# An expert slot table made by one-hot matmuls instead of indexed writes to memory

## The chip, the core and the metric

The kernel runs on one core of one Trainium2 chip. The metric is the time of one execution on the device in microseconds (us), lower being better. The engines are TensorE (PE in the profile, its weight loads PEld), VectorE (DVE), ScalarE (ACT), GpSimd (POOL) and SyncE (SP), which here only issues DMAs.

## What is computed

The input `x` has 1250 tokens of 1024 features. It is normalised; a graph convolution over 40000 weighted edges and a linear attention with 16 heads are computed from it and added to it. The sum is normalised again and goes through a mixture of 8 experts, whose result is added. Cut to what matters here:

```python
logits = h @ router_weight.T; probs = softmax(logits)          # h: 1250 x 1024, 8 experts
topk_probs, selected = top_k(probs, 2); topk_probs /= topk_probs.sum(-1)
# each token has 2 choices; within an expert the choices are ranked by weight, capacity 391
weight_order = argsort(-flat_weights, stable=True)
sort_order = weight_order[argsort(flat_experts[weight_order], stable=True)]
slot = arange(2500) - offsets[se]; keep = slot < 391
kept_w = where(keep, sw, 0) / token_sum_of_kept_weights
expert_inputs[se * 391 + slot] = h[st]                          # for kept choices
out[st] += ffn_e(expert_inputs)[se * 391 + slot] * kept_w
```

So for each expert a table is needed that says, for each of its slots, which token sits there and with what weight. This table is what the change makes in another way.

## The kernel before

The tokens are handled as 10 tiles of 125 (`NT`, `TT`). All engines have their program written out by hand, with semaphores between them; an engine's order is the order of its code. Normalisation, the graph's matrix, attention and the two dense projections come first (to about 890 us), then the aggregation over the graph with the residual, the second norm and the router's logits, tile by tile (to about 1024 us). Then comes the stage that the change touches:

1. **Routing.** VectorE takes the logits (L1083), gets probabilities with ScalarE's Exp (L599), the two choices, their weights `wk` and the tile `vo` (L1132). TensorE transposes `vo` in 30 pieces (L1461); ScalarE evacuates the first 16 into `vot` (L602), VectorE the rest (L1139).
2. **Ranking.** For each of 20 pairs of a tile i and a choice k, r = 2i + k, TensorE makes a row of all 1250 tokens in three matmuls (L1472), and `ranked(r)` on VectorE counts in two or three passes (L1151, L1154, L1156) how many choices come before each one of the tile (`counts`).
3. **Seating.** After r = 9 and after r = 19 `seated(h)` (L1160 to L1176) turns the counts of five tiles into `sidx`, the number of the slot, and `slots`, a record of token, token, weight and zero.
4. **Table.** GpSimd writes 20 times 125 records of 16 bytes to their slots in `tok_d` in DRAM, each time with one indirect DMA (L731), waits for all, and loads the table with one DMA into `places_tok` (L735): 98 partitions by 8 experts by 4 parts by 4 words. `tok_d` has been filled with blanks in the first microseconds (L679).
5. **Experts.** GpSimd gathers expert 0's rows of the normalised input with four indirect DMAs (L744, `rows`), then the four parts of its running sums (L750, `arow`). TensorE transposes the rows (L1482), ScalarE and VectorE split them into a high and a low half (`ex_hi` L617, `ex_lo` L1186), and `up(0)` begins. Every product is three matmuls (high by high, high by low, low by high: L1236 to L1238). In the loop over the experts the next expert's rows are gathered, transposed and split beside the matmuls of the present one.

The experts' weights come in 512 KB parts into `raw` (four parts of two blocks each), are copied to a high half by ScalarE (`s_hi`, L612) and to a low half by VectorE (`s_lo`, L1191). A part of `raw` is loaded anew by SP (L460) as soon as VectorE has made the low halves of what was in it. For expert 0 there are three such loads: `wpre`, `wgate`, `wpost`. On ScalarE all three high halves stand ahead of `ex_hi` of expert 0; on VectorE all three low halves stand behind the last `seated`, and ahead of `ex_lo` of expert 0:

```python
            moe_lo(0, 0, s0_hi, s0_lo)
            moe_lo(0, 1, s1_hi, s1_lo)
            moe_lo(0, 2, s2_hi, s2_lo)
            dve.wait_ge(tok_in, 16)
            ex_split_lo(0)
```

`steps.then(instruction)` makes an engine wait for its own instruction before it goes on.

Of the kernel before, what the change touches and what calls it, by code (L numbers as in the profile page):

```python
# [5 lines left out]
F32 = mybir.dt.float32  # L6
FR = mybir.dt.float32r
BF16 = mybir.dt.bfloat16
# [6 lines left out]
TT = 125  # L15
# [29 lines left out]
CONST = 11  # L45
NX = 8
HALF = NT // 2
# [43 lines left out]
def build(nc, x, edges_c, w_c, wmain, bqkv, bg, wr_t, wpre, wgate, wpost, out, debug=None):  # L91
    with ExitStack() as ctx:
# [145 lines left out]
        sidx = at(take(80), [TT, 2, NT], I32, "sidx")  # L238
        gidx = at(take(80), [TT, 2, NT], I32, "gidx")
        slots = at(take(320), [TT, 2, NT, 4], F32, "slots")  # L240
# [12 lines left out]
        blank = at(EBO, [CA, NX * 4, 4], I32, "blank")  # L253
# [10 lines left out]
        tok_d = dram("tok_d", [NX * CAPR, 4])  # L264
# [42 lines left out]
        tok_zero = sem("tok_zero")  # L307
# [42 lines left out]
        sidx_ok = sem("sidx_ok")  # L350
        kw_ok = sem("kw_ok")
        tok_st = sem("tok_st")
        tok_in = sem("tok_in")
# [24 lines left out]
        tok_v = tok_d.rearrange("(e p a) f -> p e (a f)", a=4, p=CA)  # L378
# [97 lines left out]
        def _(act):  # L476
# [27 lines left out]
            for cg in range(HG):  # L504
                act.wait_ge(bias_free, cg + 1)
                for k in range(2):
                    act.dma_start(bkv[:, k, :], bqkv[cg * SC + (k + 1) * D:cg * SC + (k + 1) * D + SC].partition_broadcast(TT)).then_inc(bias_in, 16)
                act.dma_start(bq[:, :], bqkv[cg * SC:(cg + 1) * SC].rearrange("(j p) -> p j", p=128),
                              allow_slow_non_contiguous=True).then_inc(bias_in, 16)
                if cg == 0:  # L510
                    act.wait_ge(tok_zero, 16)
# [88 lines left out]
            for k in range(2):  # L600
                act.wait_ge(vo_tr, k + 1)
                act.copy(vot[:, 8 * k:8 * k + 8, :].rearrange("p (b t) u -> p b (t u)", b=2),  # L602
                         P[0:RW, 2 * k:2 * k + 2, 0:4 * TT]).then_inc(vot_ok, 1)
# [16 lines left out]
            split_moe(0, 0, s0_hi)  # L620
            split_moe(0, 1, s1_hi)
            split_moe(0, 2, s2_hi)
            ex_split_hi(0)
# [22 lines left out]
        def _(pool):  # L646
            steps = Count(pool, pool_step)
            nc.gpsimd.memset(minus[:, :], -1.0).then_inc(const_ok, 1)
            steps.then(nc.gpsimd.memset(blank[:, :, :], 0))
            nc.gpsimd.memset(blank[:, :, 1:2], 100000).then_inc(const_ok, 1)  # L650
# [28 lines left out]
            pool.dma_start(tok_d.rearrange("(p n) f -> p (n f)", p=CA),  # L679
                           blank[:, :, :].rearrange("p n f -> p (n f)").bitcast(F32)).then_inc(tok_zero, 16)  # L680
# [40 lines left out]
            for f in range(2):  # L721
                nc.gpsimd.iota(slots[:, :, :, f:f + 1].bitcast(I32).rearrange("p k i o -> p k (i o)"), [[0, 2], [TT, NT]], base=0,
                               channel_multiplier=1).then_inc(const_ok, 1)
            nc.gpsimd.memset(slots[:, :, :, 3:4], 0.0).then_inc(const_ok, 1)
            pool.wait_ge(tok_zero, 16)
            pool.wait_ge(const_ok, CONST + 5)
            for i in range(NT):
                if i % HALF == 0:
                    pool.wait_ge(sidx_ok, i // HALF + 1)
                for k in range(2):  # L730
                    pool.indirect_dma_start(out=tok_d, out_offset=bass.IndirectOffsetOnAxis(ap=sidx[:, k, i:i + 1], axis=0),  # L731
                                            in_=slots[:, k, i, :], in_offset=None, bounds_check=NX * CAPR - 1,
                                            oob_is_err=False).then_inc(tok_st, 16)
            pool.wait_ge(tok_st, 16 * 2 * NT)
            pool.dma_start(places_tok[:, :, :, :].rearrange("p e a f -> p e (a f)"), tok_v).then_inc(tok_in, 16)  # L735
# [38 lines left out]
        def _(dve):  # L774
# [305 lines left out]

            s = small
# [40 lines left out]
            for k, cm in enumerate(("cm1", "cm2")):  # L1122
                v.tensor_copy(thr_hi[:, k, :], wk[:, k, :])
                v.tensor_scalar(ebase[:, k, :], s[cm][:, :], float(CAPR), float(CAPR * NX), ALU.mult, ALU.add)
                for r in (0, RW - NX):
                    ins = v.tensor_copy(vo[:, NT * (k + 1):NT * (k + 2), r:r + NX], s[("ohe1", "ohe2")[k]][:, :, :])
# [6 lines left out]
            steps.then(v.memset(counts[:, :, :, :], 0.0))  # L1133
            for k in range(2, 4):
# [25 lines left out]
            def seated(h):  # L1160

                t = slice(h * HALF, (h + 1) * HALF)
                dve.wait_ge(row_ok, 2 * HALF * (h + 1))
                steps.then(v.tensor_tensor(place[:, :, t], counts[:, 0, :, t], counts[:, 1, :, t], ALU.add))
                steps.then(v.tensor_tensor(place[:, :, t], place[:, :, t], counts[:, 2, :, t], ALU.add))
                steps.then(v.tensor_scalar(kept[:, :, t], place[:, :, t], float(CAP), None, ALU.is_lt))
                v.tensor_scalar(counts[:, 0, :, t], kept[:, :, t], -100000.0, 100000.0, ALU.mult, ALU.add)
                steps.then(v.scalar_tensor_tensor(out=place[:, :, t], in0=place[:, :, t], scalar=float(CAP), in1=ebase[:, :, t],
                                                  op0=ALU.min, op1=ALU.add))
                v.tensor_tensor(sidx[:, :, t], place[:, :, t], counts[:, 0, :, t], ALU.add)  # L1170
                steps.then(v.tensor_tensor(kept[:, :, t], kept[:, :, t], wk[:, :, t], ALU.mult))
                steps.then(v.tensor_tensor(s["den"][:, t], kept[:, 0, t], kept[:, 1, t], ALU.add))
                steps.then(v.tensor_scalar(s["den"][:, t], s["den"][:, t], EPS, None, ALU.max))
                steps.then(v.reciprocal(s["den"][:, t], s["den"][:, t]))
                v.tensor_tensor(slots[:, :, t, 2:3].rearrange("p k i o -> p k (i o)"), kept[:, :, t],
                                s["den"][:, None, t].broadcast_to([TT, 2, HALF]), ALU.mult).then_inc(sidx_ok, 1)  # L1176

            for r in range(2 * NT):
                ranked(r)
                if r % NT == NT - 1:  # L1180
                    seated(r // NT)

            def ex_split_lo(e1, chunks=range(HC)):
                for h in chunks:
                    dve.wait_ge(exh, e1 * 8 + (h + 1))
                    v.tensor_tensor(ex_lo[:, h, :], P[:, h % 2, 0:CAPR], ex_hi[:, h, :].bitcast(F32), ALU.subtract).then_inc(exl, 1)  # L1186

            def moe_lo(e, k, hi, lo, slots=range(8)):
                for q in slots:
                    dve.wait_ge(hi_ok, e * 24 + (MOE + 8 * k + q + 1))  # L1190
                    v.tensor_tensor(lo[:, q, :], raw[:, q, :], hi[:, q, :].bitcast(F32), ALU.subtract).then_inc(lo_ok, 1)  # L1191
# [282 lines left out]


# [90 lines left out]
```

## Time and profile before

| | |
|---|---|
| median of three runs | 1627.86 us (1626.81 to 1630.96) |
| the profiled execution | 1625.6 us, of it 1623.9 us span |
| mean granted TensorE clock | 0.935 |
| TensorE busy | 1387.7 us (85%) |
| VectorE busy | 942.0 us (58%) |
| ScalarE busy | 437.4 us (27%) |
| GpSimd busy | 645.0 us (40%) |

The span is the time between the first and the last thing that the profiler saw; times in the rows count from its start. Shares are means over stages that have different limits, so the stage around 1020 to 1130 us has to be read by itself.

### The profile page before, as it was taken

The page shows a single profiled execution, that of the slowest core. Times are in us where ns is not written, and L with a number is a line of the kernel's source. Part 1 is how long each engine was busy: PE and PEld are TensorE (multiplying, and loading weights), DVE is VectorE, ACT ScalarE, POOL GpSimd, SP SyncE. Part 2 cuts the span into 40 slices and gives each one's busy share as a digit, 9 for nine tenths or more (in the row PEclk, how much of TensorE's full clock was granted, in tenths as well). Part 3 has the DMA queues.
Part 4 walks back from the last instruction along what each step waited for, and adds up shares of the span by engine and source line. Part 5 has one row for each costly group of instructions (what it writes and reads, how often), then busy time and mean ns, then how long its engine had stood idle before and what let it go on. Part 6 is the DMA issues. An engine that isn't in the chain of part 4 may idle for free.

```text
span 1623.9 us, 22578 instructions
## 1 busy us (share of the span) xinstructions
PE 1387.7 (85%) x7584; PEld 1168.4 (72%) x7584; DVE 942.0 (58%) x1863; ACT 437.4 (27%) x871; POOL 645.0 (40%) x585
## 2 busy tenths in 40 slices
PE   1479999769998879999969999634999999999996
PEld 1357779757778857777747777423897897897894
DVE  7966555636655378888856455692436436436431
ACT  2112011202011225665540000211324324324320
POOL 3588888888888512222201111053021221221210
PEclk9999999979999889999989999555999999999998
DMA  4321121231121220000054433136275575575531
GB/s 136 78 67 16 41 54 19 34 83 15 42 55 18 56 85 21 20 20 20 21 159 124 138 112 114 65 93 185 65 209 172 144 205 182 147 203 187 148 105 34
DMA packets 71084, 149.94 MB, mean 92 GB/s; under 512 B 20410, under 2 KB 30818, under 8 KB 71009
## 3 DMA queue, kind: packets, MB, share of 16 engines
q1 hardware_dynamic: 45400, 108.64, 21.2%
q0 software_dynamic: 23600, 38.82, 11.4%
q10 hardware_dynamic: 2009, 1.51, 0.3%
q8 instruction: 45, 0.74, 0.2%
q14 instruction: 30, 0.25, 0.0%
HBM read 116.24 MB, written 34.91 MB: 93 GB/s over the span
## 4 chain that ended last, share of the span: by engine, by line
PE 74%; DVE 14%; DMA 5%; issue 4%; ACT 1%; POOL 1%; ACTq 0%; SPq 0%; POOLq 0%; DVEq 0%; PEldq 0%
PE P L1236 20%; PE P L1237 20%; PE P L1238 20%; PE P L1388 7%; PE P L1482 2%; PE P L1441 1%; DMA bq<-bqkv 1%; DMA yraw<-y_d 1%; DVE s_lo L830 1%; PE P L1301 1%; PE P L1380 1%; DVE hits L1156 1%; PE P L1315 1%; DMA attn_d<-sa 1%; PE P L1261 1%
## 5 line engine op out<-in xcount | busy, mean ns | idle before, releaser
L699 POOL DMA_INDIRECT rec_d<-rec_b,place_e x320 | 405.4, 1267 | 133.3 <-issue 133.3
L1236 PE MATMUL P<-s_hi,xt_hi 128*125 128x512 f32 x480 | 203.6, 424 | 3.9 <-DVE s_lo L830 3.9
L1237 PE MATMUL P<-s_lo,xt_hi 128*125 128x512 f32 x480 | 191.5, 399 | 0.0
L1238 PE MATMUL P<-s_hi,xt_lo 128*125 128x512 f32 x480 | 191.3, 399 | 0.0
L1236 PE MATMUL P<-ex_hi,s_hi 128*128 128x392 f32 x512 | 176.7, 345 | 5.1 <-PE P L1238 5.1
L1237 PE MATMUL P<-ex_lo,s_hi 128*128 128x392 f32 x512 | 175.2, 342 | 0.0
L766 POOL DMA_INDIRECT out<-arow,places_tok x32 | 41.6, 1299 | 335.1 <-DVE arow L1207 335.1
L1238 PE MATMUL P<-ex_hi,s_lo 128*128 128x392 f32 x512 | 174.6, 341 | 0.0
L708 POOL TENSOR_TENSOR mvt<-ohd,rl_b 128x252 f32<-128x252 bf16 x104 | 64.1, 616 | 197.6 <-DVE ohd L994 197.6
L1196 DVE TENSOR_TENSOR gf<-sg,P 128x392 f32<-128x392 f32 x32 | 18.0, 563 | 205.9 <-ACT sg L630 205.9
L612 ACT CAST s_hi<-raw 128x512 fp32r<-128x512 f32 x192 | 107.3, 621 | 78.6 <-DMA raw<-wgate 46.7
L1191 DVE TENSOR_TENSOR s_lo<-raw,s_hi 128x512 fp32r<-128x512 f32 x192 | 121.8, 688 | 4.1 <-ACT s_hi L612 4.0
L1388 PE MATMUL P<-mvt,ohs 128*125 128x128 f32 x832 | 117.9, 285 | 2.4 <-ACT mvt L538 0.2
L1238 PEld LDWEIGHTS P<-s_hi,xt_lo 128*125 128x125 f32 x480 | 90.5, 189 | 23.2
L1236 PEld LDWEIGHTS P<-s_hi,xt_hi 128*125 128x125 f32 x480 | 91.2, 190 | 20.7 <-DVE xt_lo L852 4.2
L1236 PE MATMUL P<-s_hi,g_hi 128*98 128x512 f32 x256 | 103.7, 405 | 0.3 <-PE P L1238 0.3
L1388 PEld LDWEIGHTS P<-mvt,ohs 128*125 128x125 f32 x832 | 99.5, 188 | 5.7 <-issue 0.9
L1237 PEld LDWEIGHTS P<-s_lo,xt_hi 128*125 128x125 f32 x480 | 91.1, 190 | 16.7
L1236 PEld LDWEIGHTS P<-ex_hi,s_hi 128*128 128x128 f32 x512 | 96.8, 189 | 8.3 <-issue 8.3
L1237 PE MATMUL P<-s_lo,g_hi 128*98 128x512 f32 x256 | 100.6, 393 | 0.0
L1238 PE MATMUL P<-s_hi,g_lo 128*98 128x512 f32 x256 | 100.4, 392 | 0.0
L538 ACT ACTIVATE mvt<-ohd,rl_b 128x126 f32<-128x126 bf16 x208 | 71.9, 393 | 97.7 <-DVE ohd L994 97.4
(246 smaller groups left out, 2750.0 us busy)
## 6 DMA issues: line engine op xcount, KB each, us to landing
raw<-wmain SPq DMA_DIRECT2D x32, 512.0 KB, 5.3
raw<-wpre SPq DMA_DIRECT2D x32, 512.0 KB, 5.3
raw<-wgate SPq DMA_DIRECT2D x32, 512.0 KB, 4.5
raw<-wpost SPq DMA_DIRECT2D x32, 512.0 KB, 4.8
rec_d<-rec_b,place_e POOLq DMA_INDIRECT x320, 2.6
attn_d<-sa SPq DMA_DIRECT2D x8, 625.0 KB
xin<-x SPq DMA_DIRECT2D x10, 448.0 KB
y_d<-ty SPq DMA_DIRECT2D x20, 224.0 KB
```

The lines of the kernel that those rows point to most:

```text
L538: act.activation(mvt[:, k % 2, c, 0:TT + 1], ohd[:, k % 2, c, 0:TT + 1], ACT.Copy, scale=rl_b[:, k * CG + c, 0:2].bitcast(F32)).then_inc(m ...
L612: act.copy(dst[:, s, :], raw[:, s, :]).then_inc(hi_ok, 1)
L699: pool.indirect_dma_start(out=rec_d, out_offset=bass.IndirectOffsetOnAxis(ap=place_e[:, k:k + 1], axis=0), in_=rec_b[:, k, :].bitcast(F32) ...
L708: nc.gpsimd.tensor_tensor(mvt[:, k % 2, 2:CG, 0:TT + 1], ohd[:, k % 2, 2:CG, 0:TT + 1], rl_b[:, k * CG + 2:(k + 1) * CG, 0:2].bitcast(F32) ...
L766: pool.indirect_dma_start(out=out, out_offset=place(e, a, 1), in_=arow[a][:, :], in_offset=None, bounds_check=T - 1, oob_is_err=False).the ...
L1191: v.tensor_tensor(lo[:, q, :], raw[:, q, :], hi[:, q, :].bitcast(F32), ALU.subtract).then_inc(lo_ok, 1)
L1196: v.tensor_tensor(gf[:, m % 2, :], sg[:, m % 2, :], P[:, 2 + m % 2, 0:CAPR], ALU.mult).then_inc(gf_ok, 1)
L1236: mm(out, lh, rh, start=first, stop=False)
L1237: mm(out, lh, rl_, start=False, stop=False)
L1238: return mm(out, ll, rh, start=False, stop=last)
L1388: ins = mm(flat[0:TT, low:][:, bass.ds(spot[c], 128)], ohs[:, p, c, :], mvt[:, p, c, :], start=False, stop=True, skip_group_check=True)
L1482: ins = nc.tensor.transpose(P[:, h % 2, a * CA:(a + 1) * CA], rows[:, a, h * 128:(h + 1) * 128], ident[0:CA, 0:CA])
```

## The change

- The indexed writes, the DRAM table `tok_d`, its blanks and its load are gone.
- A slot number is split into a level (0 to 97, the partition in `places_tok`) and a spot (expert by part, 32 of them). `seated` now makes, in bf16, a one-hot row of 98 for the level and one of 32 for the spot, and the latter times the token's two digits (partition, tile + 1). It is called after r = 15 for tiles 0 to 7 and after r = 19 for tiles 8 and 9.
- TensorE adds up 20 matmuls, level by (digit, spot), 98 by 64, in PSUM bank 6. Three VectorE instructions turn the result into the row number of the gathers, and two more into that of the later stores.
- The weights follow behind: VectorE normalises them, splits each in three bf16 parts, multiplies them with the spots (`weight_at`), and TensorE adds up 20 matmuls of 98 by 96 in bank 7. They are needed only with expert 0's results.
- Low halves of `wpre` for expert 0 (`moe_lo(0, 0)`) are moved on VectorE ahead of the evacuation of `vot`; on ScalarE the high halves (`split_moe(0, 0)`) are moved ahead of its part of that. `moe_lo(0, 1)` stands behind the making of the weights, and `moe_lo(0, 2)` and `split_moe(0, 2)` behind expert 0's `ex_lo` and `ex_hi`.

```diff
@@ ScalarE
-            for k in range(2):
-                act.wait_ge(vo_tr, k + 1)
-                act.copy(vot[...], P[...]).then_inc(vot_ok, 1)
             act.wait_ge(lg_evac, 1)
             split_moe(0, 0, s0_hi)
+            for k in range(2):
+                act.wait_ge(vo_tr, k + 1)
+                act.copy(vot[...], P[...]).then_inc(vot_ok, 1)
             split_moe(0, 1, s1_hi)
+            ex_split_hi(0)
             split_moe(0, 2, s2_hi)
-            ex_split_hi(0)
@@ GpSimd
-            for i in range(NT):
-                if i % HALF == 0:
-                    pool.wait_ge(sidx_ok, i // HALF + 1)
-                for k in range(2):
-                    pool.indirect_dma_start(out=tok_d, out_offset=bass.IndirectOffsetOnAxis(ap=sidx[:, k, i:i + 1], axis=0),
-                                            in_=slots[:, k, i, :], ...).then_inc(tok_st, 16)
-            pool.wait_ge(tok_st, 16 * 2 * NT)
-            pool.dma_start(places_tok[...], tok_v).then_inc(tok_in, 16)
...
             for c in range(2):
                 pool.wait_ge(x2_st[c], 32 * NT)
-            pool.wait_ge(tok_in, 16)
+            pool.wait_ge(place_in, 1)
             gather_rows(0)
             gather_sums(0)
+            pool.wait_ge(place_in, 2)
@@ VectorE
             steps.then(v.memset(counts[:, :, :, :], 0.0))
+            moe_lo(0, 0, s0_hi, s0_lo)
             for k in range(2, 4):
...
+            def seated(a, b):
+                t = slice(a, b)
+                steps.then(v.tensor_reduce(place[:, :, t], counts[:, :, :, t].rearrange("p c k i -> p k i c"), X, ALU.add))
+                steps.then(v.scalar_tensor_tensor(out=place[:, :, t], in0=place[:, :, t], scalar=float(CAP), in1=place[:, :, t],
+                                                  op0=ALU.is_ge, op1=ALU.add))
+                v.tensor_tensor(spot_e[:, :, t], place[:, :, t], ebase[:, :, t], ALU.add)
+                steps.then(v.tensor_scalar(level[:, :, t], place[:, :, t], 0.25, 0.625, ALU.mult, ALU.add))
+                steps.then(v.tensor_scalar(level[:, :, t], level[:, :, t], MAGIC, MAGIC, ALU.add, ALU.subtract))
+                v.tensor_tensor(oh_level[:, :, t, :], iota[...], level[...], ALU.is_equal)
+                steps.then(v.scalar_tensor_tensor(out=spot_e[:, :, t], in0=level[:, :, t], scalar=-4.0, in1=spot_e[:, :, t],
+                                                  op0=ALU.mult, op1=ALU.add))
+                steps.then(v.tensor_tensor(oh_spot[:, :, t, :], iota[...], spot_e[...], ALU.is_equal))
+                for f in range(2):
+                    ins = v.tensor_tensor(token_at[:, :, t, f, :], oh_spot[:, :, t, :], token[...], ALU.mult)
+                ins.then_inc(seat_ok, 1)
...
+            dve.wait_ge(found_mm, 1)
+            steps.then(v.tensor_scalar(found[:, 0, :], P[0:CA, 6, NX * 4:NX * 8], float(TT), -float(TT), ALU.mult, ALU.add))
+            steps.then(v.tensor_tensor(found[:, 1, :], P[0:CA, 6, 0:NX * 4], found[:, 0, :], ALU.add))
+            v.tensor_scalar(of_p[:, 0, :].bitcast(I32), found[:, 1, :], 0.0, None, ALU.max).then_inc(place_in, 1)
...
+            for f in range(3):
+                ins = v.tensor_tensor(weight_at[:, :, :, f, :], oh_spot[:, :, :, :], wpart[...], ALU.mult)
+            ins.then_inc(weight_ok, 1)
+            moe_lo(0, 1, s1_hi, s1_lo)
+            dve.wait_ge(found_mm, 2)
+            steps.then(v.tensor_reduce(of_p[:, 2, :], P[0:CA, 7, 0:NX * 12]..., X, ALU.add))
...
-            moe_lo(0, 0, s0_hi, s0_lo)
-            moe_lo(0, 1, s1_hi, s1_lo)
+            ex_split_lo(0)
             moe_lo(0, 2, s2_hi, s2_lo)
-            dve.wait_ge(tok_in, 16)
-            ex_split_lo(0)
@@ TensorE, behind the row matmuls
+            for n, (a, b) in enumerate(SEATS):
+                pe.wait_ge(seat_ok, n + 1)
+                for k in range(2):
+                    for i in range(a, b):
+                        ins = mm(P[0:CA, 6, 0:NX * 8], oh_level[:, k, i, :], token_at[:, k, i, :, :]..., ...)
+            ins.then_inc(found_mm, 1)
+            pe.wait_ge(weight_ok, 1)
+            for k in range(2):
+                for i in range(NT):
+                    ins = mm(P[0:CA, 7, 0:NX * 12], oh_level[:, k, i, :], weight_at[:, k, i, :, :]..., ...)
+            ins.then_inc(found_mm, 1)
```

## Rows read from the trace of the kernel before

**Rows 1.** Chain that ended last, 1120 to 1624 us: its shares by line

```profile
by line: PE P L1236 30.6%; PE P L1237 30.0%; PE P L1238 29.9%; PE P L1482 4.7%; issue 1.7%; DVE ex_lo L1186 0.3%; ACT ex_hi L617 0.2%; POOL out L766 0.2%; DVE arow L1207 0.2%; POOLq L766 0.0%
```

**Rows 2.** The same chain, 1079 to 1130 us: start, duration, what

```profile
1096.41 1.19 POOL tok_d L731
...
1097.90 4.22 DMA tok_d<-slots,sidx
1102.42 3.74 DMA places_tok<-tok_d
...
1107.19 0.38 POOL rows L744
...
1111.28 6.61 DMA rows<-h_d,places_tok
1117.93 0.93 PE P L1482 x4
```

**Rows 3.** Windows of 4 us: engines' busy time, granted clock, DMA share, GB/s

```profile
1114.00:1118.00 4.00, 0.07 (x1) 0.08 (x2) 0.00 (x0) 0.00 (x0) 3.02 (x3) 0.50 1.04 233
...
1126.00:1130.00 4.00, 4.00 (x14) 4.00 (x14) 0.87 (x2) 1.65 (x2) 2.70 (x3) 0.53 0.37 103
1130.00:1134.00 4.00, 4.00 (x25) 4.00 (x24) 0.00 (x0) 0.00 (x0) 1.41 (x2) 1.00 0.74 190
```

**Rows 4.** Timeline of VectorE around both calls of `seated`

```profile
1059.22 0.09 DVE L1156 DVE_READ_ACCUMULATOR hits<-P,thr,ones 125x1 f32 x1
...
1061.24 0.87 DVE L1151 SCALAR_TENSOR_TENSOR hits<-P,thr,ones 125x625 bf16<-125x625 f32 x1
...
1079.70 0.09 DVE L1156 DVE_READ_ACCUMULATOR hits<-P,thr,ones 125x1 f32 x1
...
1081.63 0.18 DVE L1175 TENSOR_TENSOR slots<-kept,den 125x10 f32<-125x10 f32 x1
```

**Rows 5.** VectorE instructions of 80, 3200 and 1000 elements a partition

```profile
1025.45 0.24 DVE L1098 TENSOR_TENSOR pr<-pr,den 125x80 f32<-125x80 f32 x1
...
L792 DVE TENSOR_TENSOR oh_s<-iota,tc x1: 3478/3478/3478, 19.6 to 19.6; 125x3200 bf16<-125x3200 f32 x1
...
L802 DVE TENSOR_TENSOR bkt_oh<-iotab,bkt x32: 1184/1192/1231, 36.9 to 490.3; 125x1000 bf16<-125x1000 bf16 x32
```

**Rows 6.** Timeline: groups of small matmuls on TensorE

```profile
26.63 2.86 PE L1252 MATMUL P<-oh_s,oh_d 125*80 125x80 bf16 x40 [26.63 <-DVE oh_d L792]
...
1032.70 5.77 PE L1461 MATMUL P<-ident,vo 125*40 125x125 f32 x30 [8.94 <-DVE vo L1132]
```

**Rows 7.** GpSimd's indexed writes: one, all 20, and the last ten grouped

```profile
1082.70 1.36 POOL L731 DMA_INDIRECT tok_d<-slots,sidx  x1 [5.63 <-DVE slots L1175]
...
L731 POOL DMA_INDIRECT tok_d<-slots,sidx x20: 1186/1191/1704, 1062.4 to 1097.9; - x20
...
L731 POOL DMA_INDIRECT tok_d<-slots,sidx x10 | 13.6, 1364 | 8.4 <-DVE slots L1175 5.6 <-issue 2.7
```

**Rows 8.** Timeline and DMA issues around routing, and the first low halves

```profile
1016.12 2.36 SPq L460 DMA_DIRECT2D raw<-wpre  x4
...
raw<-wpre SPq DMA_DIRECT2D x4, 512.0 KB, 6.3
...
1024.63 0.27 ACT L599 ACTIVATE pr<-pr 125x80 f32<-125x80 f32 x1 [3.14 <-DVE pr L1094]
...
1032.61 0.11 DVE L1133 MEMSET counts<- 125x60 f32 x1
...
1034.60 0.99 ACT L602 CAST vot<-P 40x1000 fp32r<-40x1000 f32 x1 [9.70 <-PE P L1461]
...
1037.15 4.26 ACT L612 CAST s_hi<-raw 128x512 fp32r<-128x512 f32 x8
1037.94 2.17 DVE L1139 CAST vot<-P 40x500 fp32r<-40x500 f32 x4 [5.22 <-PE P L1461]
...
1081.72 4.90 DVE L1191 TENSOR_TENSOR s_lo<-raw,s_hi 128x512 fp32r<-128x512 f32 x8
```

More of the change, by code:

```diff
@@ L237, in build @@
         io8 = at(take(32), [TT, NX], F32, "io8")
-        sidx = at(take(80), [TT, 2, NT], I32, "sidx")
-        gidx = at(take(80), [TT, 2, NT], I32, "gidx")
-        slots = at(take(320), [TT, 2, NT, 4], F32, "slots")
+        level = at(take(80), [TT, 2, NT], F32, "level")
+        spot_e = at(take(80), [TT, 2, NT], F32, "spot_e")
+        token = at(take(160), [TT, 2, 2, NT], F32, "token")
+        wpart = at(take(120), [TT, 3, 2, NT], BF16, "wpart")
+        found = at(take(384), [CA, 3, NX * 4], F32, "found")
+        oh_level = at(WR + 32768, [TT, 2, NT, CA], BF16, "oh_level")
+        oh_spot = at(WR + 36704, [TT, 2, NT, NX * 4], BF16, "oh_spot")
+        token_at = at(WR + 37984, [TT, 2, NT, 2, NX * 4], BF16, "token_at")
+        weight_at = at(WR + 40544, [TT, 2, NT, 3, NX * 4], BF16, "weight_at")
         places_tok = at(take(512), [CA, NX, 4, 4], F32, "places_tok")
@@ L349, in build @@
         row_ok = sem("row_ok")
[L350 to L353, printed above, removed]
+        seat_ok = sem("seat_ok")
+        weight_ok = sem("weight_ok")
+        found_mm = sem("found_mm")
+        place_in = sem("place_in")
         rows_in = sem("rows_in")
@@ L1078, in _, with ex_split_lo, moe_lo @@
                 residual(NT - 2 + c, c, NT - 1 + c, steps)
+            def ex_split_lo(e1, chunks=range(HC)):
+                for h in chunks:
+                    dve.wait_ge(exh, e1 * 8 + (h + 1))
+                    v.tensor_tensor(ex_lo[:, h, :], P[:, h % 2, 0:CAPR], ex_hi[:, h, :].bitcast(F32), ALU.subtract).then_inc(exl, 1)
+            def moe_lo(e, k, hi, lo, slots=range(8)):
+                for q in slots:
+                    dve.wait_ge(hi_ok, e * 24 + (MOE + 8 * k + q + 1))
+                    v.tensor_tensor(lo[:, q, :], raw[:, q, :], hi[:, q, :].bitcast(F32), ALU.subtract).then_inc(lo_ok, 1)
             s = small
@@ L1158, in ranked @@
                                        accum_out=counts[:, 2, k, i:i + 1]).then_inc(row_ok, 1)
[L1160 to L1176, printed above, removed]
@@ new lines, in seated @@
+            def seated(a, b):
[6 more added lines that the diff above has]
+                steps.then(v.tensor_scalar(level[:, :, t], level[:, :, t], MAGIC, MAGIC, ALU.add, ALU.subtract))
+                v.tensor_tensor(oh_level[:, :, t, :], iota[0:TT, None, None, 0:CA].broadcast_to([TT, 2, b - a, CA]),
+                                level[:, :, t, None].broadcast_to([TT, 2, b - a, CA]), ALU.is_equal)
+                steps.then(v.scalar_tensor_tensor(out=spot_e[:, :, t], in0=level[:, :, t], scalar=-4.0, in1=spot_e[:, :, t],
+                                                  op0=ALU.mult, op1=ALU.add))
+                steps.then(v.tensor_tensor(oh_spot[:, :, t, :], iota[0:TT, None, None, 0:NX * 4].broadcast_to([TT, 2, b - a, NX * 4]),
+                                           spot_e[:, :, t, None].broadcast_to([TT, 2, b - a, NX * 4]), ALU.is_equal))
+                for f in range(2):
+                    ins = v.tensor_tensor(token_at[:, :, t, f, :], oh_spot[:, :, t, :],
+                                          token[:, f, :, t, None].broadcast_to([TT, 2, b - a, NX * 4]), ALU.mult)
+                ins.then_inc(seat_ok, 1)
@@ L1178, in _ @@
             for r in range(2 * NT):
                 ranked(r)
[L1180 to L1191, printed above, removed]
+                for a, b in SEATS:
+                    if r == 2 * b - 1:
+                        dve.wait_ge(row_ok, r + 1)
+                        if a == 0:
+                            dve.wait_ge(const_ok, CONST + 4)
+                        seated(a, b)
@@ new lines, in _ @@
+            v.tensor_tensor(of_p[:, 1, :].bitcast(I32), found[:, 1, :], found[:, 2, :], ALU.add).then_inc(place_in, 1)
+            steps.then(v.tensor_scalar(kept[:, :, :], place[:, :, :], float(CAP), None, ALU.is_lt))
+            steps.then(v.tensor_tensor(kept[:, :, :], kept[:, :, :], wk[:, :, :], ALU.mult))
+            steps.then(v.tensor_tensor(s["den"][:, :], kept[:, 0, :], kept[:, 1, :], ALU.add))
+            steps.then(v.tensor_scalar(s["den"][:, :], s["den"][:, :], EPS, None, ALU.max))
@@ new lines, in _ @@
+            steps.then(v.reciprocal(s["den"][:, :], s["den"][:, :]))
+            steps.then(v.tensor_tensor(kept[:, :, :], kept[:, :, :], s["den"][:, None, :].broadcast_to([TT, 2, NT]), ALU.mult))
+            for f in range(3):
+                steps.then(v.tensor_copy(wpart[:, f, :, :], kept[:, :, :]))
+                if f < 2:
+                    steps.then(v.tensor_tensor(kept[:, :, :], kept[:, :, :], wpart[:, f, :, :], ALU.subtract))
+            for f in range(3):
+                ins = v.tensor_tensor(weight_at[:, :, :, f, :], oh_spot[:, :, :, :],
+                                      wpart[:, f, :, :, None].broadcast_to([TT, 2, NT, NX * 4]), ALU.mult)
@@ L1193, in swiglu @@
+            ins.then_inc(weight_ok, 1)
+            moe_lo(0, 1, s1_hi, s1_lo)
+            dve.wait_ge(found_mm, 2)
+            steps.then(v.tensor_reduce(of_p[:, 2, :], P[0:CA, 7, 0:NX * 12].rearrange("p (f s) -> p s f", f=3), X, ALU.add))
             def swiglu(e, st):
```

38 lines of the change are left out of this document (15 added, 23 removed).

## The prediction

> **What bounds the kernel now.** I read the page first: TensorE is the busiest engine (85% in the table above), so only the places where it stands still can be won without less matmul work. Then the chain that ended last. From 1120 us on it lies for 95% on TensorE, experts' matmuls and transposes [rows 1]: whatever comes earlier to that point moves the end by as much, one for one. Before it the chain runs over VectorE's ranking, GpSimd's indexed writes, the landing of the last one, the table's load, the gather of expert 0's rows and its landing [rows 2]. The transposes start at 1117.93; behind the last count, read out at 1079.79 [rows 4], that is 38.14 us in which TensorE has nothing. The timelines then give each engine's order and durations around this stage, and windows give the clock and the DMA load.
>
> **What is removed.** From the last count (1079.79) to the start of the first gather (1107.19) [rows 2, 4]: 27.40 us. It is made of `seated` (to 1081.81), 0.89 to GpSimd's first write at 1082.70 [rows 4, 7], ten writes to 1099.1, a landing, and the load (1102.42, 3.74 long, and 1.03 until the gather) [rows 2]. All of that lies on the chain, and nothing else runs that TensorE needs: so it counts in full, less what comes in its place.
>
> **Prices on VectorE.** 80 elements take 0.24 us and 3200 take 3.478 [rows 5]: 0.157 fixed and 1.038 ns an element, whether the inputs are f32 or bf16 (1000 bf16 elements: 1.195 by this, 1.192 measured). An instruction that is waited for costs 0.035 more, one that isn't overlaps the next by 0.08. With these the eleven of the old `seated` (nine waits) come to 1.99, against 1.93 from 1059.31 to 1061.24 [rows 4]: good enough.
>
> **Seating in the ranking.** The counting is VectorE's own chain, so the first call counts in full. Old: 1.93. New, for eight tiles (16 values, 1568 for `oh_level`, 512 for `oh_spot` and for each digit): reduction 0.24, four small steps 0.84, `spot_e` 0.10, `oh_level` 1.71, `oh_spot` 0.73, two digits 1.22, the first wait 0.04: 4.88. It delays the last count by 2.95, to 1082.74.
>
> **Seating behind it.** For two tiles (4, 392, 128, 128): 0.20 + 0.78 + 0.08 + 0.49 + 0.33 + 0.50 + 0.04 = 2.42, to 1085.16. The first 16 matmuls are hidden: they can start when TensorE has made the last row, and the last two rankings and this call cover them.
>
> **The last four matmuls.** Forty bf16 matmuls of 125 by 80 took 2.86, thirty f32 transposes 5.77, mostly at the low clock, and four f32 transposes 0.93 [rows 2, 6]. So four bf16 ones with start and end: between 0.4 and 0.95; I take 0.6, nearest the bf16 row but at half clock, and 0.07 for the hand-over.
>
> **The table's three instructions.** 32 elements each, two waited for: 0.07 + 0.23 + 0.23 + 0.19 = 0.72. Ready at 1086.55.
>
> **To the first gather.** 0.89 after the old `seated` [rows 4, 7], 1.03 after the load [rows 2]: I take 0.9, so 1087.45, 19.74 us earlier than 1107.19.
>
> **The gather itself.** It took 10.74 from its start to the transposes [rows 2]. The DMA engines were full then, at 233 GB/s [rows 3], with this kernel's gathers alone. What is new beside it: VectorE works on. Behind the table it makes the second index (0.3), twelve small steps of the weights (2.3), three products of 640 elements (2.25), then `moe_lo(0, 1)`, 4.9 by [rows 8]: to about 1096.3. After its first two blocks, at about 1092.7, SP starts to load `wpost`, and that shares the DMA engines with the last third of the rows (due at about 1098.2). From nothing (this queue's packets fit between) to 2 us (half the share for the last 2 us of data, with a late start): I take 1.0.
>
> VectorE beside GpSimd also has a row: the ten writes issued beside `s_lo` took 1.364 on average, against 1.191 in the median of all [rows 7], 0.17 each. The gather is bound by DMA rather than by its issue, so of four times 0.17 I count 0.3; bounds 0 and 0.7. The Trainium skill ("SBUF — State Buffer", "Who interferes with whom") has a harder rule: VectorE and GpSimd share a port pair as an exclusive lock, so an instruction with two SBUF inputs, or a copy in a two-port mode, blocks GpSimd whole. These rows show much less than a whole instruction of 0.69; the rule in full is the second rival below.
>
> **Moved low and high halves of `wpre`.** The last part of the load is issued at 1018.5 and is there 6.3 later [rows 8], at about 1024.8. ScalarE is free after Exp at 1024.9 and needs 4.26 for eight blocks: done at 1029.2, 5.4 before its `vot` part at 1034.60. VectorE needs 4.90 from 1032.72 and is done at 1037.66, before the 1037.94 at which it was released for `vot` [rows 8]. Cost 0, with 0.3 of cover; if that is gone, VectorE is at most some tenths late (bound 0.5), and all of ranking with it. The gain: `wgate` is loaded and halved long before it is needed.
>
> **The end of the stage.** ScalarE has `ex_hi` ahead of the halves of `wpost`, VectorE `ex_lo` likewise. `down(0)` needs them some 45 us later, and `raw` for expert 1 is free by then: hidden. The 20 weight matmuls fall between 1091.5 and about 1095, in TensorE's queue ahead of the transposes at 1099.5, with 4 us of cover; the weights' reduction (0.3) on VectorE ends at 1096.6, `ex_lo` is wanted at about 1101. The blanks' memsets and DMA in the first 7 us are on no chain: 0.
>
> **Sum.** 27.40 - 2.95 - 2.42 - 0.67 - 0.72 - 0.9 = 19.74; less 1.0 and 0.3: 18.4 us. Against the profiled execution's own 1625.6 that gives 1607.2. That execution lies 2.3 below the median of 1627.86 and below all three runs, so for the median I forecast 1627.86 - 18.4, 1609.4 us.
>
> **The clock.** It was low until the experts' dense matmuls had begun (0.53 in 1126 to 1130, 1.00 after) [rows 3], that is some 4 us at the 1.2 GHz level. If it rises at once, 1.9 us are won; if it takes 4 us more, 1.9 are lost. Nothing tells which: counted at 0, in the range.
>
> **Rivals.**
> 1. *VectorE becomes late.* In place of the table the last wait is for `ex_lo`, behind weights and `moe_lo(0, 1)`. It starts to cost when that work takes 4.4 us more than my 10; at half as much again it costs 0.6, at double 5.6. Then 1610 to 1615. The prices come from rows of the same forms, against it. 6%, with 1612 as its time.
> 2. *The gathers are held.* Each of the four issues waits for a whole VectorE instruction (0.82), and `wpost` takes half the DMA engines: 3.3 - 0.3 and 1.0 more, gain 14.4, 1613.5. Rows 7 show 0.17, against it; the full DMA engines in rows 3 speak for a part. 13%. It is the skill's lock, applied to every issue.
> 3. *No change.* The table wasn't what the experts waited for last: another transfer (the rows of `h2`, the weights) takes its place, and under 4.9 us remain. But those rows were stored before 1030 and the weights' halves were done by 1101, while the transposes started right at the gather's landing. 2.5%, about 1625.
> 4. *Slower.* The low halves of `wpre` now stand ahead of `vot`. If their load were late, ranking would start late by as much. It decides from a landing at 1032.7 + 18.4, 1051, that is 33 us after issue where 6.3 were measured [rows 8]; at 40 us the time would be 1635. 1.5%.
> 5. *More gain*: early clock and no collision, 3.2 more, 1606 or less: 5%.
>
> The forecast itself, 1606.5 to 1612, has 72%. The range takes in the bounds (clock 1.9 each way, collision, matmuls, and 1.5 for how runs stand to the median) and most of rival 2: 1604.5 to 1613.5. What a measurement of this kernel can tell from no change is about 0.3%, 4.9 us: faster 0.96, the same 0.025, slower 0.015.
>
> **What the profile after would show.** The first gather about 8 us behind the last count, near 1087.5; `seated` for eight tiles near 4.9; four matmuls in bank 6 in 0.4 to 0.95; transposes of expert 0 near 1099.5, at the landing of the rows and not at `ex_lo`; `vot` still released near 1037.9; from the transposes on the same 506 us. The prediction is wrong if one-hot instructions cost more per element than rows 5, if the gather lands over 3 us later than 10.74, or if the span behind the transposes grows.

## Result, and the profile after

The changed kernel takes 1610.04 us in the median of four runs (1607.55 to 1613.17), against 1629.41 (1626.81 to 1631.41) for the kernel before: a ratio of 0.989, 95% interval 0.986 to 0.992. Forecast were 1609.4 us, range 1604.5 to 1613.5; that median was counted from 1627.86, and from 1629.41 it would have been 1611.0. In the profiles the span went from 1623.9 to 1606.6 us.

The chain that ended last, over the stage (start, duration, what); it answers to [rows 2]:

```profile
1083.24 1.31 DVE hits L1149 x2
...
1086.01 0.57 DVE oh_level L1167
...
1086.69 0.30 DVE oh_spot L1171
1087.01 0.51 DVE token_at L1174 x2
...
1087.56 0.55 PE P L1495 x4
...
1088.94 0.63 issue
...
1089.84 0.35 POOL rows L730
...
1094.21 6.87 DMA rows<-h_d,places_tok
...
1101.13 0.93 PE P L1511 x4
```

The ten indexed writes and the load are gone from it; in their place stand `seated` for two tiles and four matmuls. The timeline gives the lengths, on VectorE, GpSimd and TensorE; it answers to [rows 4, 7]:

```profile
1072.68 0.09 DVE L1154 DVE_READ_ACCUMULATOR hits<-P,thr,ones 125x1 f32 x1
1072.81 0.21 DVE L1161 TENSOR_REDUCE place<-counts 125x16 f32<-125x48 f32 x1
...
1073.77 1.79 DVE L1167 TENSOR_TENSOR oh_level<-iota,level 125x1568 bf16<-125x1568 f32 x1
...
1075.68 0.69 DVE L1171 TENSOR_TENSOR oh_spot<-iota,spot_e 125x512 bf16<-125x512 f32 x1
1076.41 1.29 DVE L1174 TENSOR_TENSOR token_at<-oh_spot,token 125x512 bf16<-125x512 bf16 x2
1077.62 1.25 DVE L1149 SCALAR_TENSOR_TENSOR hits<-P,thr,ones 125x1000 bf16<-125x1000 f32 x1
...
1085.01 0.08 DVE L1154 DVE_READ_ACCUMULATOR hits<-P,thr,ones 125x1 f32 x1
...
1087.56 0.54 PE L1495 MATMUL P<-token_at,oh_level 125*98 125x64 bf16 x4 [3.24 <-DVE token_at L1174]
...
1088.59 0.20 DVE L1191 TENSOR_SCALAR places_tok<-found 98x32 int32<-98x32 f32 x1
...
1089.84 1.16 POOL L730 DMA_INDIRECT rows<-h_d,places_tok  x1 [73.63 <-DVE places_tok L1193]
```

The first call of `seated` holds VectorE from 1072.77 to 1077.62, 4.85 us; from the last count (1085.09) to the first gather are 4.75 us, where there were 27.40. Further up, the moved halves (ScalarE's, VectorE's, and VectorE's part of `vot`), to be read against [rows 8]:

```profile
1027.18 4.24 ACT L609 CAST s_hi<-raw 128x512 fp32r<-128x512 f32 x8
...
1035.13 4.91 DVE L1076 TENSOR_TENSOR s_lo<-raw,s_hi 128x512 fp32r<-128x512 f32 x8
...
1040.31 1.84 DVE L1137 CAST vot<-P 40x500 fp32r<-40x500 f32 x3 [0.27 <-PE P L1477]
```

`vot` was still released by TensorE, 0.27 us after VectorE was free.

**How the runs are compared below.** Profiles reach this stage at different times: VectorE took the logits at 1023.80 in the kernel before and at 1026.18 here. The stage is therefore cut at events. Each number is a difference of two rows: logits taken to last count read (the end of the row that reads it out); last count to first gather; first gather to the first transpose of expert 0; logits to the end of the span.

| kernel | logits at | to last count | to first gather | to transposes | logits to end |
|---|---|---|---|---|---|
| before | 1023.8 | 55.99 | 27.40 | 10.74 | 600.1 |
| changed | 1026.2 | 58.91 | 4.75 | 11.29 | 580.4 |
| changed, second profile | 1029.4 | 58.89 | 4.75 | 12.45 | 581.3 |

### The profile page after: what moved, and what is told of

It is laid out like the page before. It is cut to its first block, busy times and chain, and to the rows that moved or that the text cites. A ratio compares the mean times of both kernels' runs of the same rounds, so it can differ in the third digit from the quotient of the medians.

```text
span 1606.6 us, 22632 instructions
## 1 busy us (share of the span) xinstructions
PE 1390.0 (87%) x7624; PEld 1170.1 (73%) x7624; DVE 950.3 (59%) x1881; ACT 437.1 (27%) x871; POOL 620.7 (39%) x560
## 3 DMA queue, kind: packets, MB, share of 16 engines
q10 hardware_dynamic: 2009, 1.51, 0.3%
## 4 chain that ended last, share of the span: by engine, by line
PE 74%; DVE 15%; DMA 4%; issue 4%; ACT 1%; ACTq 0%; SPq 0%; POOL 0%; DVEq 0%; POOLq 0%; PEldq 0%
PE P L1252 20%; PE P L1253 20%; PE P L1254 20%; PE P L1404 6%; PE P L1511 2%; DVE s_lo L817 1%; PE P L1457 1%; DMA bq<-bqkv 1%; PE P L1317 1%; DVE hits L1154 1%; DMA yraw<-y_d 1%; DMA attn_d<-sa 1%; PE P L1277 1%; PE P L1396 1%; PE P L1331 1%
```

## Experiments

### The two halves of the change apart

The change does two things: it makes the table in another way, and it moves the halves of expert 0's weights. `order_only` is the kernel before with only the second:

```diff
@@ ScalarE
-            for k in range(2):
-                act.wait_ge(vo_tr, k + 1)
-                act.copy(vot[...], P[...]).then_inc(vot_ok, 1)
...
             split_moe(0, 0, s0_hi)
+            for k in range(2):
+                act.wait_ge(vo_tr, k + 1)
+                act.copy(vot[...], P[...]).then_inc(vot_ok, 1)
             split_moe(0, 1, s1_hi)
-            split_moe(0, 2, s2_hi)
             ex_split_hi(0)
+            split_moe(0, 2, s2_hi)
@@ VectorE
             steps.then(v.memset(counts[:, :, :, :], 0.0))
+            moe_lo(0, 0, s0_hi, s0_lo)
...
-            moe_lo(0, 0, s0_hi, s0_lo)
             moe_lo(0, 1, s1_hi, s1_lo)
-            moe_lo(0, 2, s2_hi, s2_lo)
             dve.wait_ge(tok_in, 16)
             ex_split_lo(0)
+            moe_lo(0, 2, s2_hi, s2_lo)
```

> The kernel before, with the table still written and loaded through DRAM, and with only the order of the high and low halves changed as in the change. My theory: the table's way through DRAM is what the chain waits for, so the first gather of rows still starts about 27 us behind the last count; at most some 1 us is won because fewer of the 20 indexed writes are issued beside low halves (0.17 us each). Median within 1.5 us of the kernel before. Rival theory, that the early low halves carry the gain: 8 us or more faster.

Ratio to the kernel before 0.998 (0.996 to 0.9997), some 3 us: more than the 1.5 that I allowed, and far from the rival's 8. Logits to end are 596.6 against 600.1. The first gather starts 23.77 us behind the last count, not 27.40. The chain of waits shows where 3.6 us came from, beside [rows 2]:

```profile
1102.07 1.19 POOL tok_d L731
1103.56 2.58 DMA tok_d<-slots,sidx
1106.44 2.70 DMA places_tok<-tok_d
```

The last write landed in 2.58 us instead of 4.22 and the load in 2.70 instead of 3.74. No weights were being loaded at that moment: the DMA engines moved 2 GB/s in 1103 to 1106 us here, and 267 GB/s in 1098 to 1102 in the kernel before. Only three of the ten writes were issued beside low halves, which took off the other 1.0 us. My 1 us left out the landings.

`table_only` is the changed kernel with the old order of the halves:

```diff
@@ VectorE
             steps.then(v.memset(counts[:, :, :, :], 0.0))
-            moe_lo(0, 0, s0_hi, s0_lo)
...
             ins.then_inc(weight_ok, 1)
+            moe_lo(0, 0, s0_hi, s0_lo)
             moe_lo(0, 1, s1_hi, s1_lo)
+            moe_lo(0, 2, s2_hi, s2_lo)
...
             ex_split_lo(0)
-            moe_lo(0, 2, s2_hi, s2_lo)
@@ ScalarE
-            split_moe(0, 0, s0_hi)
             for k in range(2):
...
+            split_moe(0, 0, s0_hi)
             split_moe(0, 1, s1_hi)
-            ex_split_hi(0)
             split_moe(0, 2, s2_hi)
+            ex_split_hi(0)
```

> The changed kernel with the old order of the halves: all three low halves of expert 0 on VectorE behind the weights and ahead of ex_lo, all high halves on ScalarE behind vot and ahead of ex_hi. My theory: the first gather starts as in the changed kernel, 4.8 us behind the last count, but VectorE and ScalarE then have 24 halves each with loads between, some 20 us, so ex_lo starts about 11 us later than in the changed kernel and the wait moves from the table to the halves: 8 us (6 to 11) faster than before, that is near 1621. Rival theory, that the table alone brings it and the order is worth nothing: 18 us faster, near 1611.

It is no faster than the kernel before: 1.0002 (0.9985 to 1.002); logits to end 600.7. Both theories were wrong: I had priced the first `ex_lo` 11 us later than in the changed kernel, and it came 18.8 later. The first gather starts 4.74 us behind the last count, and the rows are there 12.07 us later; then all stands still. The timeline of ScalarE, VectorE and SyncE (with two rows of TensorE; the brackets: idle time before, and what ended it):

```profile
1098.57 3.94 SPq L462 DMA_DIRECT2D raw<-wgate  x4
...
1105.51 1.57 PE L1511 MATMUL P<-ident,rows 98*128 98x98 f32 x8 [6.23 <-DMA rows<-h_d,places_tok]
1105.68 1.14 ACT L609 CAST s_hi<-raw 128x512 fp32r<-128x512 f32 x2 [58.36 <-DMA raw<-wgate]
...
1109.22 1.14 ACT L609 CAST s_hi<-raw 128x512 fp32r<-128x512 f32 x2 [2.40 <-DMA raw<-wgate]
...
1112.87 1.14 ACT L609 CAST s_hi<-raw 128x512 fp32r<-128x512 f32 x2 [2.50 <-DMA raw<-wgate]
...
1117.36 1.29 DVE L1076 TENSOR_TENSOR s_lo<-raw,s_hi 128x512 fp32r<-128x512 f32 x2 [2.55 <-ACT s_hi L609]
...
1125.84 1.04 DVE L1071 TENSOR_TENSOR ex_lo<-P,ex_hi 128x392 fp32r<-128x392 f32 x2
1126.46 1.57 PE L1511 MATMUL P<-ident,rows 98*128 98x98 f32 x8 [19.38 <-DVE ex_lo L1071]
```

`wgate` can be loaded only when VectorE has freed `raw`, now right behind the table: its load and the eight gathers meet on the DMA engines. Its parts land 3.6 us apart, and `ex_lo` comes 20.3 us behind the landing of the rows, where it came 1.5 behind in the changed kernel. The wait has moved from the table to the weights, and kept about its length (22.7 us were taken off ahead of the gather).

### What in the order matters

`pre_early` has `wpre` early, and `wpost` ahead of `ex_hi` and `ex_lo` again:

```diff
             split_moe(0, 1, s1_hi)
-            ex_split_hi(0)
             split_moe(0, 2, s2_hi)
+            ex_split_hi(0)
...
             moe_lo(0, 1, s1_hi, s1_lo)
+            moe_lo(0, 2, s2_hi, s2_lo)
...
             ex_split_lo(0)
-            moe_lo(0, 2, s2_hi, s2_lo)
```

> The changed kernel with only the halves of wpre (expert 0) early, and the halves of wpost ahead of ex_hi and ex_lo again, as in the old order. It parts the 19.4 us that the old order cost with the new table. Theory A: what costs is that wgate's load can't start before VectorE has freed raw behind the table, and then has to share the DMA engines with the gathers; with wpre early, wgate is there in time, only wpost's loads stand in the way, and ex_lo starts about 4 to 7 us later than in the changed kernel: median near 1616. Theory B: the place of ex_hi and ex_lo behind any load decides, the number of loads doesn't: ex_lo 12 us or more later, 1622 or above.

Ratio 0.9965 (0.9947 to 0.9982), logits to end 593.1. The timeline of TensorE, ScalarE and VectorE:

```profile
1105.74 1.57 PE L1511 MATMUL P<-ident,rows 98*128 98x98 f32 x8 [6.17 <-DMA rows<-h_d,places_tok]
...
1116.97 1.14 ACT L609 CAST s_hi<-raw 128x512 fp32r<-128x512 f32 x2 [2.50 <-DMA raw<-wpost]
...
1119.12 1.04 DVE L1071 TENSOR_TENSOR ex_lo<-P,ex_hi 128x392 fp32r<-128x392 f32 x2
```

`ex_lo` comes 13.4 us behind the landing, 11.8 later than in the changed kernel. That is nearer to theory B in size, but B's other half fails, that the number of loads doesn't matter: one load in the way costs 12.2 us to the end, all three 19.8. The one load costs so much because it now meets the gathers, by this estimate: its last part took some 14 us to land; at the 4.8 of such a part in the kernel before, `ex_lo` would have come about 9 earlier. DMA issues in 1096 to 1120 us (count, size, median time from issue to landing):

```profile
raw<-wpost SPq DMA_DIRECT2D x4, 512.0 KB, 10.7
...
arow<-out,places_tok POOLq DMA_INDIRECT x4, 13.0
```

10.7 us where such a part took 4.8 in the median over the kernel before. So `wpost` has to stand behind `ex_lo`, and with it ahead, the early `wpre` is worth the 7.6 us between this kernel and `table_only`. A kernel with `wpost` behind and `wpre` late was not run. By an estimate from `table_only`, where the low halves of `wgate` were ready at 1118.65, it would be some 11.6 us late: both moves are needed.

`sums_late` tests the sharing itself: `table_only` with the gather of expert 0's running sums moved behind its transposes and the next expert's gather of rows.

```diff
             gather_rows(0)
-            gather_sums(0)
...
                     gather_rows(e + 1)
+                if e == 0:
+                    gather_sums(0)
```

> The new table with the old order of the halves (as in table_only), and expert 0's running sums gathered only behind the transposes, so that 1.6 of 3.2 MB of gathers don't share the DMA engines with the load of wgate. Theory: in table_only wgate's parts landed one every 3.6 us behind the gathers, against one every 2 us in the kernel before, and VectorE and ScalarE waited for each; with half of the gathers gone, ex_lo starts at least 5 us earlier than the 20.3 behind the landing of the rows, and from the logits to the first Silu it takes 108 us or less instead of 113.1. Rival theory, that the serial work of VectorE and ScalarE on 24 halves takes that long whatever the DMA engines do: no change from 113.1.

Logits to first Silu: 106.3 us against 113.1, and to the end 594.0 against 600.7; `ex_lo` 13.1 behind the landing instead of 20.3; ratio 0.994 (0.9925 to 0.996) against 1.0002. `wgate` landed in 7.5 us against 10.6, `wpost` in 4.6 against 8.7. With the same work on VectorE and ScalarE, taking 1.6 MB off the DMA engines wins 7 us: the sharing is shown. The 11.5 us by which `ex_lo` is still later than in the changed kernel are near the 11 that I had priced for the halves; the four gathers of the rows still meet `wgate` in them.

### The terms of the sum

`one_seat` calls `seated` once, for all ten tiles:

```diff
-SEATS = [(0, 8), (8, NT)]
+SEATS = [(0, NT)]
```

> The changed kernel with one call of seated for all ten tiles behind the last count. My theory: a price per element and per instruction, wherever the call stands, since ranking is VectorE's own chain: one call costs 5.6 us where the two cost 4.8 and 2.4, so 1.7 are saved, but 20 matmuls instead of 4 stand behind it, 1.4 us more (16 took 1.54). Together within 0.5 us of the changed kernel. From the last count to the first gather 9.4 us instead of 4.75. Rival theory, that the eight tiles seated earlier are hidden: 4.5 us slower than the changed kernel.

The last count comes 53.93 behind the logits, the first gather 9.42 behind it: 63.35 together, against 63.66 and 63.64. Logits to end 580.7 against 580.4 and 581.3; 0.9895 (0.986 to 0.993). The price is the same wherever the call stands: the 4.5 of the rival did not come.

`after_again` is the changed kernel once more.

> The changed kernel once more, for what repeats. In its first profile VectorE took the logits at 1026.2 us, in that of the kernel before at 1023.8, with the same work ahead of it. My theory: these 2.4 us are the granted clock's play between executions (0.60 and 0.52 in 26 to 100 us against 1.00) and will be another number now, anywhere from 1022 to 1027; from the logits to the transposes of expert 0 it is 75 us again, within 0.5. Rival theory, that the change itself costs them (another start, another place of the tiles): 1026 again.

Logits at 1029.4, outside my 1022 to 1027; from there to the first gather 63.64 us, as before, but 12.45 instead of 11.29 to the transposes: 76.1 in all, outside the 0.5. Ratio 0.990 (0.986 to 0.994). Over all twelve profiles the logits were taken between 1020.7 and 1030.5, with the same work ahead but for the blanks. The early clock isn't the reason: in three profiles it was granted at 0.61 to 0.65 in 26 to 60 us and 0.52 to 0.53 in 60 to 100, with the logits at 1022.8, 1026.2 and 1030.5; in the other nine it was 1.00, with the logits at 1020.7 to 1030.4. What moves that stretch stays open.

`late_wpost` holds SyncE's load of `wpost` until the rows are there:

```diff
             load_moe(0, 1, wgate[:, 0, :, :])
+            sp.wait_ge(rows_in, 64)
             load_moe(0, 2, wpost[:, 0, :, :])
```

> The changed kernel with a wait of SyncE for expert 0's rows ahead of the loads of wpost. From the first gather to the transposes it took 11.3 us in the changed kernel's first profile and 12.5 in its second, 10.7 in the kernel before. If sharing the DMA engines with wpost costs the difference, it is 10.9 or less now. If it is the issue of the gathers beside VectorE or the gathers' own spread, it stays at 11.3 to 12.5. The halves of wpost then are made some 3 us later, still over 5 us ahead of the first product that needs ScalarE and VectorE: no loss. The median moves by under 1.5 us either way.

```profile
1088.52 6.20 DMA rows<-h_d,places_tok
1094.77 0.93 PE P L1512 x4
...
```

(the chain of waits). The first gather started at 1084.15: 10.62 us to the transposes, against 11.29 and 12.45, and 11.98 to 12.37 in the six other kernels that load weights beside the rows. One profile would not carry this, but two more kernels in this document have no load beside the rows, `order_only` (10.87) and `best` (10.21), and with the kernel before (10.74) all four lie below all eight with a load. The sharing costs 0.7 to 1.8 us against this kernel; the issue of the gathers, the same here (1.16, 1.06, 1.24, 1.05), costs nothing that shows. Logits to end 579.8, 1.1 under the mean of the changed kernel's two profiles, which are 0.9 apart; ratio 0.9865 (0.983 to 0.990).

`pool_seat` takes the first call's one-hot rows off VectorE, whose first call then ends with `spot_e`; TensorE waits for GpSimd's products instead:

```diff
@@ GpSimd, column index minus number; g is nc.gpsimd
+            g.tensor_tensor(oh_spot[...], iota[...], spot_e[...], ALU.subtract).then_inc(diff_ok, 1)
+            g.tensor_tensor(oh_level[...], iota[...], level[...], ALU.subtract).then_inc(diff_ok, 1)
+            pool.wait_ge(hot_ok, 1)
+            for f in range(2):
+                ins = g.tensor_tensor(token_at[:, :, t, f, :], oh_spot[:, :, t, :], token[...], ALU.mult)
+            ins.then_inc(pool_seat, 1)
@@ ScalarE, behind the halves of wgate, relu(1 - x * x)
+            for n, hot in enumerate((oh_spot, oh_level)):
+                part = hot[:, :, slice(*SEATS[0]), :]
+                act.wait_ge(diff_ok, n + 1)
+                act.activation(part, part, ACT.Square).then_inc(hot_half, 1)
+                act.wait_ge(hot_half, n + 1)
+                act.activation(part, part, ACT.Relu, bias=ones[0:TT, 0:1], scale=-1.0).then_inc(hot_ok, 1)
```

> The changed kernel with the one-hot rows of the first eight tiles made off VectorE: GpSimd subtracts the number from the column index, ScalarE squares it and takes relu(1 - it), GpSimd multiplies the spots with the digits. Where the first call of seated really stands on the chain in full, VectorE's part of it falls from 4.8 us to 1.2, and the last count comes 3.6 earlier. What could take it back: GpSimd's own time. Its products of 252 elements took 0.62 us, so some 3.4 for the levels, 3.6 for spots and digits, and ScalarE four passes of 0.5 to 1.5, with 8 us of cover: so 2 to 3.6 us faster than the changed kernel. Rival, that ranking has other slack and the call was hidden: no gain in the time from the logits to the first gather (63.7 us).

The timeline of GpSimd, ScalarE and TensorE:

```profile
1075.18 2.81 POOL L741 TENSOR_TENSOR oh_level<-iota,level 125x1568 bf16<-125x1568 f32 x1
...
1077.95 2.05 POOL L745 TENSOR_TENSOR token_at<-oh_spot,token 125x512 bf16<-125x512 bf16 x2
1078.03 1.51 ACT L631 ACTIVATE oh_level<-oh_level 125x1568 bf16<-125x1568 bf16 x1 [1.38 <-POOL oh_level L741]
1079.57 1.60 ACT L633 ACTIVATE oh_level<-oh_level,ones 125x1568 bf16<-125x1568 bf16 x1
1081.32 1.51 PE L1528 MATMUL P<-token_at,oh_level 125*98 125x64 bf16 x16 [2.13 <-ACT oh_level L633]
...
1083.89 0.54 PE L1528 MATMUL P<-token_at,oh_level 125*98 125x64 bf16 x4 [1.07 <-DVE token_at L1204]
```

The last count comes 55.16 us behind the logits, 3.75 earlier; TensorE is still 1.07 us early for the last four matmuls, so the other engines' work is covered. Logits to end 577.2; ratio 0.986 (0.982 to 0.9895). The call was on the chain in full.

`warm` adds 18 matmuls without use ahead of expert 0's transposes, and one behind each group of them:

```diff
+            for _ in range(18):
+                mm(P[:, 5, 0:CAPR], s0_hi[:, 0, 0:128], s0_hi[:, 1, 0:CAPR], start=True, stop=True)
+            for h in range(HC):
+                transposes(0, (h,))
+                mm(P[:, 5, 0:CAPR], s0_hi[:, 0, 0:128], s0_hi[:, 1, 0:CAPR], start=True, stop=True)
```

> The changed kernel with 18 matmuls of 392 columns without use ahead of expert 0's transposes, and one behind each of the eight groups of transposes, all into a bank that up(0) later overwrites. TensorE stands still for 5.5 us there, the transposes and the first 3.1 us of the experts' matmuls run at 1.2 GHz. If the clock rises before the transposes, they are shorter by 4 times 0.46 and the first matmuls by 1.4: from the landing of the rows to the first Silu 15 us instead of 17.9, 3 us faster. If the clock stays low in spite of them, the added matmuls cost up to 1 us.

Windows of 4 us (PE, PEld, DVE, ACT and POOL busy, then granted clock, DMA share, GB/s), this kernel:

```profile
1092.00:1096.00 4.00, 4.00 (x18) 4.00 (x18) 3.06 (x6) 0.00 (x0) 3.39 (x3) 0.72 0.92 261
1096.00:1100.00 4.00, 1.67 (x13) 1.07 (x11) 0.53 (x2) 0.97 (x2) 1.63 (x2) 1.00 1.02 295
```

and the changed kernel:

```profile
1105.00:1109.00 4.00, 3.09 (x17) 2.73 (x18) 2.08 (x5) 1.84 (x4) 0.00 (x0) 0.50 1.04 270
1109.00:1113.00 4.00, 4.00 (x17) 4.00 (x17) 3.91 (x7) 3.92 (x8) 2.42 (x3) 0.63 0.95 238
```

With the added matmuls TensorE is at its 2.4 GHz level when the rows land (transposes from 1098.29); without them the whole of the transposes and the first matmuls, to 1111.8, run at 1.2. From the landing to the first Silu: 15.4 us against 17.9 and 17.6. Logits to end 578.6; ratio 0.985 (0.982 to 0.988). The ratios of `late_wpost`, `pool_seat` and `warm` overlap with the change's 0.989 (0.986 to 0.992), so what each is worth is read from the stages of one profile each.

`best` has `late_wpost`, `pool_seat` and `warm` together.

> late_wpost, pool_seat and warm together. From the logits to the first Silu they took 92.2, 89.8 and 90.9 us against 92.9 and 93.6 in the two profiles of the changed kernel. Against the mean of those, 93.25, they won 1.1, 3.5 and 2.4. They touch different links of one chain (the landing of the rows, the last count, the matmuls behind the landing), so they should add up: 86.3, within 0.7, and a median some 7 us below the changed kernel's, near 1603. If one's gain was only the spread of another (the clock's or the gather's), the sum is 88 or more.

Ratio 0.983 (0.980 to 0.986), median 1602.65, against 0.989 for the change; the two intervals meet at 0.986. Up to the first Silu it took 88.8 us, not 86.3, so by that mark the sum failed:

```profile
1114.36 1.14 ACT L615 CAST s_hi<-raw 128x512 fp32r<-128x512 f32 x2 [2.46 <-DMA raw<-wpost]
1115.52 1.28 ACT L643 ACT_TABLE_LOAD   x1
1116.82 0.50 ACT L643 ACTIVATE sg<-P 128x392 f32<-128x392 f32 x1
```

ScalarE has `wpost` ahead of Silu, and held back it now makes the Silu late. TensorE doesn't wait for it yet: logits to end are 572.9, where the three gains (1.1, 3.6 and 2.3 off a mean of 580.9) would give 573.9. The mark was badly chosen; by the one that counts, though it was taken up after the result, they add up. Some 0.4 of it is the gather, which at 10.21 was the shortest of all.

## Why the prediction was right

- **Removed.** 27.40 to 4.75 us behind the last count; predicted 27.40 to 4.71. The parts: `seated` for two tiles to 1087.50, 2.41 (2.42); four matmuls to the first instruction on the table 0.64 with the hand-over (0.67); the table's three instructions to 1088.79, 0.65 (0.72, with its hand-over); to the gather 1.05 (0.9).
- **Seating in the ranking.** 4.85 against 4.88; the last count came 2.9 later than in the kernel before (55.99 to 58.91; 2.95). `one_seat` and `pool_seat` show that it counts in full wherever it stands.
- **The gather beside other work.** I took 1.3 over 10.74, and weighed 1.0 of it to the weights' load. Two profiles gave 0.55 and 1.71 more, the six others with a load beside the rows 1.24 to 1.63, and in the three without the load it was 0.5 less to 0.1 more. The size was right, and the place but for the 0.3 that I gave to the issues: `late_wpost` has the same issues and no extra time. It is the spread of this term that an execution shows most.
- **GpSimd held by VectorE.** The four issues took 1.16, 1.06, 1.25 and 1.05, together 0.33 more than in [rows 2]'s gather (1.09, 1.04, 1.04, 1.02), and beside `s_lo` the last issue of the rows took 1.05 and two of the sums' 1.50. That is far from a whole instruction each. Rival 2, from the rule of the Trainium skill ("SBUF — State Buffer", "Who interferes with whom"), fell in its strict form: the issues got longer by tenths at most. The prediction gave the rule in short; for an instruction with two SBUF inputs the section holds it only against a GpSimd instruction that reads SBUF, and it tells of a probe in which `tensor_tensor` did not stall a DMA. That is nearer to what these rows show.
- **Moved halves of `wpre`.** No cost, with 0.27 of cover (0.3).
- **Behind the transposes.** 505.5 us against 506.0, the clock's rise included, which came a little earlier (10.7 us behind the first transpose in the changed kernel, near 12 before): from the transposes to the first Silu 17.93 us, 18.40 before.
- **The other rivals.** VectorE wasn't late (1): in the changed kernel it had been idle for 3.95 us when the first `ex_lo` was released, by ScalarE. It is late with the old order, and then by 19. The load of `wpre` was there in time (4), nothing else held the gather (3), and no extra gain came (5).
- **The sum.** 18.4 for the gain; logits to end 19.7 and 18.8 in two profiles, 19.4 in the medians.

What I had wrong did not show in the number. I costed the moved halves as nothing won and nothing lost, and said only that `wgate` is there long before it is needed. In fact they are the condition of the whole gain: with the old order the new table wins nothing. The time was right because the change has both parts, and no step of the sum would have said so. In the sum this was hidden, because I had compared a chain that ends in the table with one in which the weights' chain had already been taken away. The old order's cost should have been a step of its own. In the experiments I then priced it at 11 us where it was 19, since I left out that the loads would meet the gathers.

## What to carry to other kernels

When a long wait is taken off, look at what was done under its cover, here three weight loads and their conversion. If that isn't moved out of the way first, it becomes the new wait, of the same length: here the table alone brought 0, the order alone 3 us, both 19. Judge such a change by its parts together, and ask where each transfer that becomes possible earlier will run: beside the gathers a 512 KB part took over twice its time (10.1 to 10.7 us against 4.6). Set a mark for a stage where the end of the kernel hangs on it; a later event on another engine may be late without cost.

## What the runs showed of the hardware

- Gathers lengthen plain loads much, loads the gathers less: parts of 512 KB landed 10.1 to 10.7 us after issue, by the medians, beside eight gathers of 0.4 MB, 7.5 beside the four of the rows alone, 4.6 with no gather; the rows took 11.3 to 12.5 us from the first gather to the transposes beside a load, 10.2 to 10.9 without.
- GpSimd subtracts 1568 elements a partition (f32 in, bf16 out) in 2.81 us, where VectorE compared them in 1.79; ScalarE squared them in 1.51. The detour over two engines (2.81, 1.51 and 1.60 for ScalarE's second pass) took over three times VectorE's time, and was still a gain, because it had cover.
- In a gap of 5.5 us matmuls without use brought TensorE's granted clock from 0.50 to 1.00 before the real ones, a gain of 2.3 us.
- The stretch ahead of the routing varied by up to 9.8 us between profiles (logits at 1020.7 to 1030.5) in kernels that do the same work there: half of the gain, and reason enough to cut a profile at events rather than to compare spans.
